# Second layer's attention: 128 gathered keys for each 32 queries of the second query tile, in 64x32 tiles of the TensorE array, with the values gathered by transfers

## The edit

Each 32 queries of the second tile (group k, k = 0 to 3) get 128 keys: the first 64 of the sequence, and the 64 from key 96 + 32k on, which are the 32 keys ahead of the group and its own 32. Score tiles of both query tiles are 32 queries by 128 keys, from 64x32 tiles of the array. A unit's scores shrink from 384 to 256 columns, so do masks, exponentials, weights, transposes (two instead of three) and their copies out. A step now projects the values of four heads for one sequence (256 tokens, six matmuls of 256 columns) instead of those of eight heads for 128 tokens (three of 512). SyncE then builds, per step, four 128-row value blocks in `v_near` with six transfers from SBUF to SBUF. The gates' transfers and the loads of the next layers' weights are spread over the steps.

```diff
--- before.py
+++ after.py
@@ -1139,10 +1139,11 @@
             carve(4, 512)
             x_hi, x_lo = ([rounded(f"l1_{part}_{p}", "work", xn_at + (2 * n + p) * 512, 512) for p in range(2)]
                           for n, part in enumerate(("xn_hi", "xn_lo")))
-            v_sb = [carve(4, 512) for _ in range(2)]
-            qs, ks = carve(512), carve(512)
-            pr = [[carve(384) for _ in range(UNITS)] for _ in range(2)]
-            pt = [carve(384) for _ in range(UNITS)]
+            v_own, v_near = carve(6, 256), carve(16, 256)
+            qs, ks_at = carve(512), top[0]
+            ks = carve(512)
+            pr = [[carve(256) for _ in range(UNITS)] for _ in range(2)]
+            pt = [carve(256) for _ in range(UNITS)]
             ot_at = top[0]
             carve(2, 512)
             ot_hi = [rounded(f"l1_heads_hi_{p}", "work", ot_at + p * 512, 512) for p in range(2)]
@@ -1164,7 +1165,7 @@
             h2_lo = [rounded("l1_squares_lo_0", "w_l0", 0, 512), rounded("l1_squares_lo_1", "work", sq1_at, 512)]
             sq = [in_l0(512), work[:, sq1_at:sq1_at + 512]]
             cgt, ceq = in_l0(4, E1 * E1), C["tileno"].rearrange("p (t k) -> p t k", k=E1 * E1)
-            Q0, Q1 = slice(256, 384), slice(0, 256)
+            Q0, Q1 = slice(0, 128), slice(128, 256)
             HEADS_OUT, ACC, RING = PS[4], PS[5], (PS[6], PS[7])
             gates_d = [nc.dram_tensor(f"gates_{p}", (4 * E1, 128), F32, kind="Internal").ap() for p in range(2)]
 
@@ -1186,8 +1187,8 @@
                     ITEMS.append(("b", (s - 11) // PAIRS))
                 if 0 <= s - 2 < N:
                     ITEMS.append(("u", 2 * (s - 2) + 1))
-                if s + 1 < N:
-                    ITEMS.append(("v", s + 1))
+                if 0 <= s < N:
+                    ITEMS.append(("v", s))
             place = {what: n for n, what in enumerate(ITEMS)}
             act_kinds = [kind not in "ub" for kind, _ in ITEMS]
             act_rank = [sum(act_kinds[:n]) for n in range(len(ITEMS))]
@@ -1198,7 +1199,13 @@
             def values_of(c):
 
                 i, c = divmod(c, PAIRS)
-                return i, c // 4, c % 4
+                return i, c // 2, c % 2
+
+            def own_slot(c):
+                return 2 * (c // 2 % 2) + c % 2
+
+            def near_slot(c):
+                return 4 * own_slot(c)
 
             r_full, r_act = Count(a_A, B, len(ITEMS)), Count(a_xse, B, sum(act_kinds))
             s_f, s_mx, s_ex = Count(a_s, 2 * B, UNITS * N), Count(a_sub, 2 * B, UNITS * N), Count(a_exp, 2 * B, UNITS * N)
@@ -1210,6 +1217,9 @@
             f_h, f_q, f_d, y_s, g_w = (Count(sem("l1_" + n), 0, total) for n, total in (
                 ("gated", 2 * N), ("squared", 2 * N), ("down", N), ("sum_out", PASSES), ("gates", PASSES)))
             f_hi, f_lo, s_or = (Count(sem("l1_" + n), 0, total) for n, total in (("squares_hi", 2 * N), ("squares_lo", 2 * N), ("heads_rest", N)))
+            v_in, NEAR = sem("l1_values_near"), 16 * 6
+            l2_at = [width("l2") * n // 8 for n in range(9)]
+            w_all["l2"] = w_all["l3"] = 16 * 9
             g_out, g_in = sem("l1_gates_out"), [sem(f"l1_gates_in{p}") for p in range(4)]
             ended.update(f_d=f_d, y_s=y_s, r_full=r_full, r_taken=r_act, xs_s=xs_s, dv=dv, s_f=s_f, s_mx=s_mx, s_ex=s_ex, s_rc=s_rc, s_nm=s_nm, s_t=s_t, s_te=s_te,
                          s_pv=s_pv, s_ot=s_ot, o_f=o_f, o_e=o_e, ln_v=ln_v, ln_p=ln_p, ln_x=ln_x)
@@ -1260,49 +1270,62 @@
 
                 def values(c):
                     to = ring("v", c)
-                    i, h, t = values_of(c)
-                    ts, ws = slice(t * 128, (t + 1) * 128), slice(h * 512, (h + 1) * 512)
+                    i, m, p = values_of(c)
+                    ws = slice(m * 256, (m + 1) * 256)
                     past(pe, xs_s, i + 1)
-                    pe.matmul(to, x_hi[i % 2][:, ts], wv_hi1[:, ws], start=True, stop=False)
-                    pe.matmul(to, x_hi[i % 2][:, ts], wv_lo1[:, ws], start=False, stop=False)
-                    pe.matmul(to, x_lo[i % 2][:, ts], wv_hi1[:, ws], start=False, stop=True).then_inc(r_full.s, 1)
+                    for t in range(2):
+                        ts, half_bank = slice((2 * p + t) * 128, (2 * p + t + 1) * 128), to[:, t * 256:(t + 1) * 256]
+                        pe.matmul(half_bank, x_hi[i % 2][:, ts], wv_hi1[:, ws], start=True, stop=False, skip_group_check=True)
+                        pe.matmul(half_bank, x_hi[i % 2][:, ts], wv_lo1[:, ws], start=False, stop=False, skip_group_check=True)
+                        mm = pe.matmul(half_bank, x_lo[i % 2][:, ts], wv_hi1[:, ws], start=False, stop=True, skip_group_check=True)
+                    mm.then_inc(r_full.s, 1)
 
                 def scores(g):
                     taken(pe, "k", g)
                     for p in range(2):
                         past(pe, s_te, UNITS * (g - 2) + 2 * p + 2)
                         at = p * 256
-                        for n in range(2):
-                            r = slice(64 * n, 64 * n + 64)
-                            pe.matmul(PS[2 * p + n][:, Q0], qs[r, at:at + 128], ks[r, at:at + 128], start=True, stop=True, skip_group_check=True)
-                        for n in range(2):
-                            r = slice(64 * n, 64 * n + 64)
-                            pe.matmul(PS[2 * p + n][:, Q1], qs[r, at + 128:at + 256], ks[r, at:at + 256], start=True, stop=True,
-                                      skip_group_check=True).then_inc(s_f.s, 1)
+                        for k in range(4):
+                            for n in range(2):
+                                r, rows_, mine = slice(64 * n, 64 * n + 64), slice(32 * k, 32 * k + 32), slice(at + 32 * k, at + 32 * k + 32)
+                                pe.matmul(PS[2 * p + n][rows_, Q0], qs[r, mine], ks[r, at:at + 128], start=True, stop=True, skip_group_check=True)
+                        for k in range(4):
+                            for n in range(2):
+                                r, rows_ = slice(64 * n, 64 * n + 64), slice(32 * k, 32 * k + 32)
+                                mine, apart = slice(at + 128 + 32 * k, at + 160 + 32 * k), 96 + 32 * k
+                                near = work[r, ks_at + at:ks_at + at + 2 * apart].rearrange("p (a k) -> p a k", k=apart)[:, :, 0:64]
+                                mm = pe.matmul(PS[2 * p + n][rows_, Q1].rearrange("p (a k) -> p a k", k=64), qs[r, mine], near, start=True, stop=True,
+                                               skip_group_check=True)
+                                if k == 3:
+                                    mm.then_inc(s_f.s, 1)
 
                 def weighted(g):
                     i, j = divmod(g, PAIRS)
                     past(pe, s_te, UNITS * (g + 1))
-                    taken(pe, "v", i * PAIRS + j // 4 * 4 + 3)
+                    taken(pe, "v", g // 2 * 2 + 1)
+                    pe.wait_ge(v_in, NEAR * (g // 2 * 2 + 2))
                     past(pe, s_or, g)
-                    v, at = v_sb[j // 4], j % 4 * 128
+                    at = g % 2 * 128
                     for p in range(2):
+                        own, near = own_slot(g // 2 * 2 + p), near_slot(g // 2 * 2 + p)
                         for n in range(2):
                             r, h = slice(64 * n, 64 * n + 64), slice(at + n * HD, at + (n + 1) * HD)
-                            pe.matmul(HEADS_OUT[r, p * 256:(p + 1) * 256], v[:, 2 * p, h], pt[2 * p + n][:, 0:256], start=True, stop=False,
+                            pe.matmul(HEADS_OUT[r, p * 256:p * 256 + 128], v_own[:, own, h], pt[2 * p + n][:, Q0], start=True, stop=True,
                                       skip_group_check=True)
-                        for n in range(2):
-                            r, h = slice(64 * n, 64 * n + 64), slice(at + n * HD, at + (n + 1) * HD)
-                            mm = pe.matmul(HEADS_OUT[r, p * 256 + 128:(p + 1) * 256], v[:, 2 * p + 1, h], pt[2 * p + n][:, 256:384], start=False, stop=True,
-                                           skip_group_check=True)
+                        for k in range(4):
+                            for n in range(2):
+                                r, h = slice(64 * n, 64 * n + 64), slice(at + n * HD, at + (n + 1) * HD)
+                                cols = slice(128 + 32 * k, 160 + 32 * k)
+                                mm = pe.matmul(HEADS_OUT[r, p * 256 + 128 + 32 * k:p * 256 + 160 + 32 * k], v_near[:, near + k, h], pt[2 * p + n][:, cols],
+                                               start=True, stop=True, skip_group_check=True)
                     mm.then_inc(s_pv.s, 1)
 
                 def turned(g, u):
                     past(pe, s_nm, UNITS * g + u + 1)
                     if g + 1 < N:
                         past(pe, s_mx, UNITS * (g + 1) + u + 1)
-                    for c, to in ((2, 0), (0, 1), (1, 2)):
```

(64 more changed lines are left out.)

## The computation

```python
def _L1_attn_ref(x, w_qkv, w_out):          # WINDOW = 32, GLOBAL = 64
    i = jnp.arange(seq_len)[:, None]
    j = jnp.arange(seq_len)[None, :]
    half = window // 2
    local = (j >= i - half) & (j <= i + half)
    glob = (j < global_tokens) | (i < global_tokens)
    causal = j <= i
    mask = (local | glob) & causal
...
    q, k, v = jnp.transpose((x @ w_qkv).reshape(b, s, 3, HEADS, HEAD_DIM), (2, 0, 3, 1, 4))
    scores = jnp.einsum('bhid,bhjd->bhij', q, k) * scale
    scores = jnp.where(mask, scores, -jnp.inf)
    attn = jax.nn.softmax(scores, axis=-1)
    out = jnp.einsum('bhij,bhjd->bhid', attn, v)
    return out.transpose(0, 2, 1, 3).reshape(b, s, HEADS * HEAD_DIM) @ w_out

x = x + _L1_attn_ref(xn, L1_attn_w_qkv, L1_attn_w_out) + _L1_ffn_ref(xn, ...)   # 8 experts, the best 2 gated
```

## Where the time went without the edit

| | before |
|---|---|
| time, median of 3 (lowest to highest) | 1997.01 us (1996.1 to 1997.82) |
| profiled execution, its span | 1996.68 us, 1994.3 us |
| mean granted clock of TensorE | 0.962 |
| busy share of the span: PE, DVE, ACT, POOL | 92%, 71%, 60%, 52% |
| the second layer's scores (L1280), first to last start | 426.3 to 1073.3 us |
| gates' transfers (w_f from gates), 64 of 256 KB | 5.2 us to landing |

### Profiler output for the unedited kernel

The page is one execution under the profiler, slowest core; times in us unless marked ns, Lnnn a source line. Parts: engine busy times, 40 slices in busy tenths (PEclk is TensorE's granted clock), DMA queues, the critical chain, the costliest instruction groups (busy, mean ns, idle before and its releaser), DMA issues.

```text
span 1994.3 us, 40791 instructions
## 1 busy us (share of the span) xinstructions
PE 1828.8 (92%) x13210; PEld 1343.8 (67%) x13210; DVE 1413.0 (71%) x4862; ACT 1205.5 (60%) x3497; POOL 1043.8 (52%) x1489
## 2 busy tenths in 40 slices
PE   5788787559999999999999899999998999999998
PEld 2556565347777777777776666666666777777776
DVE  6999974457777777777776666666665777777776
ACT  3444243247667676676665455555556787777785
POOL 3111345838888888888887311111114555555554
PEclk9888689879999999999999999999999999999999
DMA  6100014530102201021110000000000000000000
GB/s 194 31 1 2 2 24 127 89 96 17 39 10 96 66 17 38 10 41 28 17 37 29 1 1 1 1 1 1 1 1 1 7 2 7 7 7 7 7 2 12
DMA packets 74976, 53.66 MB, mean 27 GB/s; under 512 B 7056, under 2 KB 72976, under 8 KB 73872
## 3 DMA queue, kind: packets, MB, share of 16 engines
q1 hardware_dynamic: 69136, 46.73, 8.4%
q0 software_dynamic: 5632, 4.33, 1.6%
HBM read 40.30 MB, written 10.75 MB: 26 GB/s over the span
## 4 chain that ended last, share of the span: by engine, by line
PE 58%; DVE 11%; ACT 7%; issue 4%; POOL 2%; DMA 0%; POOLq 0%; DVEq 0%; ACTq 0%
PE bank L2249 4%; PE bank L2236 3%; PE bank L1305 3%; PE bank L2224 3%; PE bank L1280 2%; PE bank L1292 2%; PE bank L2221 2%; PE bank L1277 2%; ACT work L1395 2%; ACT work L1396 2%; PE bank L1818 2%; PE bank L1747 2%; PE bank L2201 1%; PE bank L2202 1%; PE bank L2203 1%
## 5 line engine op out<-in xcount | busy, mean ns | idle before, releaser
L2461 POOL TENSOR_TENSOR work<-work 128x128 f32<-128x128 f32 (+1 forms) x512 | 244.3, 508 | 221.0 <-DVE work L2394 221.0
L1615 POOL TENSOR_TENSOR work<-work 128x128 f32<-128x128 f32 (+1 forms) x512 | 246.5, 513 | 84.8 <-DVE work L1532 84.1
L1546 DVE SCALAR_TENSOR_TENSOR work<-bank,w_f 128x512 f32<-128x512 f32 x128 | 88.2, 689 | 105.3 <-PE bank L1328 62.5
L2399 DVE COPY work<-bank 128x384 f32<-128x384 f32 x256 | 133.9, 544 | 17.5 <-PE bank L2249 17.3
L1406 ACT ACTIVATE l_squares_hi<-work 128x512 fp32r<-128x512 f32 x128 | 80.3, 628 | 106.2 <-PE bank L1339 87.8
L1537 DVE COPY work<-bank 128x384 f32<-128x384 f32 x256 | 133.6, 543 | 15.4 <-PE bank L1305 15.4
L2304 ACT ACTIVATE work<-work 128x128 f32<-128x128 f32 x256 | 100.5, 393 | 60.0 <-DVE work L2390 60.0
L1396 ACT ACTIVATE work<-work 128x256 f32<-128x256 f32 x256 | 127.0, 496 | 0.0
L2305 ACT ACTIVATE work<-work 128x256 f32<-128x256 f32 x256 | 126.9, 496 | 0.0
L2093 POOL TENSOR_TENSOR work<-work,minus_half 128x4 f32<-128x4 f32 x8 | 8.4, 1052 | 225.1 <-DVEq L1963 225.1
L1395 ACT ACTIVATE work<-work 128x128 f32<-128x128 f32 x256 | 100.7, 393 | 42.2 <-DVE work L1528 42.2
(11 more groups left out here) (416 smaller groups left out, 5927.0 us busy)
## 6 DMA issues: line engine op xcount, KB each, us to landing
w_f<-gates SPq DMA_DIRECT2D x64, 256.0 KB, 5.2
w_l<-in_l SPq DMA_DIRECT2D x1, 3210.5 KB, 14.8
w_l<-in_l SPq DMA_DIRECT2D x2, 1540.0 KB, 7.9
w_f<-in_f SPq DMA_DIRECT2D x1, 3072.0 KB, 14.3
x_sb<-in_x SPq DMA_DIRECT2D x4, 512.0 KB, 5.7
normed_rows<-work SPq DMA_DIRECT2D x1, 2048.0 KB, 9.3
even_experts<-x_sb SPq DMA_DIRECT2D x8, 256.0 KB, 3.6
residual<-x_sb SPq DMA_DIRECT2D x1, 2048.0 KB, 9.7
```

The lines of the kernel that those rows point to most:

```text
L1615: ins_ = pool.tensor_tensor(w, w, spread(rc[:, g % 2, u, q:q + 1], w.shape[1]), ALU.mult)
L2399: dve.tensor_copy(pt[u], PS[u][:, 0:384]).then_inc(s_te.s, 1)
L2461: ins_ = pool.tensor_tensor(w, w, spread(rc[:, g % 2, u, q:q + 1], w.shape[1]), ALU.mult)
```

## On the chip

Change in run time: -1.7%.

The changed kernel takes 1962.31 us (median of four runs, 1960.72 to 1962.56; before in the same call 1996.55): 0.9828 of the time before, 95% interval 0.9811 to 0.9845. The span of the profiled execution is 1960.7 us.

What follows compares the result with a forecast made beforehand. TensorE's own time was taken as the bound: transposes -0.44, scores -0.1, weighted values 0 and value projections +0.08 gave -0.46 us per step, times 64 about -29 us: 1968 us, range 1938 to 2025.

Steps and rivals of the forecast that it cites:

- What bounds the kernel: Second layer's 64 steps: TensorE's unbroken matmuls set the time; ScalarE, VectorE and GpSimd have slack; minus 0.46 us per step.
- Transposes: In each step, four of twelve transposes removed at 0.11 us each: minus 0.44 us.
- Weighted values and value projections: Per step: weighted values 1.4 us for 1.45, no change; value projections six matmuls for three, plus 0.08 us.
- the feared pace of 53 ns for the near records: Near records paced by weight loads, with scores at 25 ns: plus 0.8 us per step, 2048 us; chance of slower 0.26.
- Scores: Score matmuls of each step: between minus 0.43 us (eight tiles concurrent) and plus 0.31 (25 ns per record); taken minus 0.1.
- Transfers: Six near-value transfers per step, about ten microseconds until needed: little waiting, except perhaps once per pass behind the gates.

## Looking back

### Why the prediction's total held while two of its steps missed

The prediction said 1968 us, 29 us less than before, and 1962.3 was measured, 34 us less. That the total is near is luck: two misses of like size cancel, 18.6 us on the scores one way and 18.1 us on the transfers the other.

In what follows a step is one of the 64 steps of the second layer (two heads of two sequences, eight steps to a pass), a record is one matmul of the trace (a float32 matmul is two), and near values are the blocks that SyncE gathers into `v_near` with six transfers a step; near records are the matmuls that read them. Gates are the gates of the experts, which SyncE stores in device memory once per pass and then loads from there, four at the start of a pass.

**What bounds the kernel: right.** The prediction held that TensorE's own time sets a step. An ordinary step is 10.01 us of unbroken TensorE work before and 9.21 after. With one more transpose per unit put back into the changed kernel (0.11 us each, four per step) the step grew to 9.66 us. The freed time of the other engines bought nothing there; only the steps where one pass gives way to the next, in which ScalarE and VectorE stand in the chain, gained other amounts (11.17 to 9.78 and to 10.71 us).

**Transposes: right.** Eight instead of twelve, forecast as minus 0.44 us per step; 1.47 us became 1.03.

**Weighted values and value projections: right to within 0.1 us.** Forecast as 0 and plus 0.08 us. The weighted values went from 1.45 to 1.50 us; sixteen near records take 0.44 us, 27 ns each, close to the 25 ns taken from layer 0's tiny matmuls. The value projections went from 0.70 to 0.71 us (six of 0.12), so the 25 ns added for each further matmul did not appear. Nor did the feared pace of 53 ns for the near records, that of a record of 128 columns (four in 0.22 us, 55 ns each). With a quarter of the columns they take half of that. "TensorEngine Tiling (Array Packing)" of the Trainium skill, section "Instruction Overhead", gives about 60 cycles of overhead per matmul (25 ns at 2.4 GHz, an estimate from this figure) and warns against tiling a dimension that is already small. The near records at 27 ns agree with such an overhead, but do not prove it: if the two column tiles did not run side by side, the same pace would follow (a quarter of twice 55 ns).

**Scores: the first step that failed.** The prediction set them between minus 0.43 us (eight tiles of the array side by side) and plus 0.31 (25 ns for each of 64 records), and took minus 0.1. They went from 1.50 to 1.11 us, minus 0.39: sixteen records of 64x32 tiles take 0.22 to 0.27 us, 14 to 17 ns each, about half of the 27 ns that records of 128 columns took on four tiles in the third layer (eight in 0.22 us). So eight tiles do run side by side and the 25 ns of a record are no floor where records fall on that many tiles. That is 0.29 us per step better than forecast, 18.6 us over 64 steps. By an estimate from these times the gain is that of the keys left out, a third of them: without a start of about 0.2 us, two thirds of the 1.30 us of before are 0.87 us, and after the change it is 0.95 us (1.11 less a start of 0.16). "TensorE: Matmul & The Clock Gate" of the Trainium skill, section "Part 3: Packing small matmuls — row/col tiling", describes tiles of both row and column groups running concurrently with about 4 ns of issue each; the trace agrees on the concurrency, at 14 ns a record in a stream where each record loads its own weights.

**Transfers: the second step that failed.** The prediction gave the near values ten microseconds per step and expected little waiting, perhaps once per pass behind the gates. The place was right, the size was not priced: with the transfers left out and all of TensorE's work kept, the layer's 64 steps (first to last scores) took 595.7 us instead of 613.8, so waits took back 18.1 us. It judged by landing time alone. Each transfer also costs SyncE 0.6 to 0.8 us of issue, 4.2 us for six, behind 2.0 to 3.6 us for the four gates and a wait of up to 2.9 us for the gates' store to land, and in the layer's 19th step, the one with the second longest wait, the last one landed 6.0 us after its issue, against a median of 2.0. From the copy out of PSUM that made 13.5 us in that step, where 9.6 were at hand. And a wait cost more than itself: after 4.1 us of it in that step the clock fell to half (0.50 over the next 5 us, about 2.4 us lost), while a wait of 1.3 us in another step left it at 1.00.

**The main cause of the outcome.** Shorter TensorE work in each of the 64 steps, 0.39 us from scores with fewer keys spread over eight tiles and 0.44 from the transposes, 50.5 us over the layer, of which the waits for gathered values returned 18.1. That these waits come from the order of issue and from one group waiting for the last, and not from the price of gathering, is shown by a kernel with the same transfers and all its arithmetic: with the later gates issued behind the near values, and separate counters for the near values of even and odd steps, the layer took 595.6 us and the kernel 1944.99 us, 0.9733 of before (0.9697 to 0.9769). The weight load of the third layer was not a needed cause: with it moved by two steps one long wait vanished, and another of the same kind came in a pass without a load. Whether it had a part in the first is not shown.

Part of the profile's difference is no effect of the change: the layer began at 422.9 us in the profile after and at 425.9 before, but between 421.9 and 427.7 in the kernels that share all that precedes it, so these 3 us are run-to-run changes in the layer ahead.

### What to carry to other kernels

When a matmul is cut into tiles, count how many different row and column tiles a run of records falls on, and not only the columns: here records of 128 columns cost 14 to 17 ns over eight tiles, and records of 32 columns 27 ns over two. Price a gather by the issuing queue's time per transfer and by what stands ahead of it in that queue, waits included, not by landing time alone, and put what TensorE waits for first ahead of what has steps to spare. Read a stage step by step: an average gain of 0.5 us per step hid 0.79 us gained in an ordinary step and two steps that were 7.8 and 6.5 us too long.

### What the runs showed of the hardware that was not expected

- Six transfers from SBUF to SBUF took 4.2 us of SyncE's queue in the step with the second longest wait, 0.6 to 0.8 us each whether they moved 32, 64 or 256 KB (single ones took up to 2.3 us elsewhere). With 1 MB of gates ahead the last landed 6.0 us after its issue; the median of its kind was 2.0.
- A wait of 1.3 us left TensorE's granted clock at 1.00; waits of 3.2, 4.1 and 5.9 us were each followed by work at the lower level (0.50 over the 5 us after the first two). With the weight load moved by two steps, one step's last transfer landed 1.8 us later than in the changed kernel, and that step took 4.9 us more.
- The 128x64 near records with 32 columns kept to 27 ns on two column tiles while 64x32 records with 128 columns went at 14 to 17 ns. Whether the weight load, the record's own overhead or a lack of overlap between the two column tiles sets the 27 ns was not tried.
